# Keeping bf16 copies of the weights in device memory for the second batch element

**Profile.** The page is one execution under the profiler, slowest core; times in us unless marked ns, Lnnn a source line. Parts: engine busy times, 40 slices in busy tenths (PEclk is TensorE's granted clock), DMA queues, the critical chain, the costliest instruction groups (busy, mean ns, idle before and its releaser), DMA issues.

```text
span 10295.8 us, 78525 instructions; the slowest of 8 cores (10220.9 to 10295.8 us)
## 1 busy us (share of the span) xinstructions
PE 6092.8 (59%) x21410; PEld 2216.0 (22%) x21410; DVE 2571.1 (25%) x4239; ACT 2175.6 (21%) x4678; POOL 469.7 (5%) x436
## 2 busy tenths in 40 slices
PE   4566556555556666645746565556555666566457
PEld 2111111111222222211221111111112222222113
DVE  1323332333233210011213323332332332100112
ACT  1122212221142311111212122212221423121112
POOL 1000000000000000011010000000000000000110
PEclk9666666666777776656876666666667777766568
DMA  3000000000331222344230000000003312223442
GB/s 111 7 9 6 7 9 9 7 7 3 121 134 58 73 88 89 98 155 154 111 110 7 9 9 7 7 9 9 7 1 121 135 58 74 88 88 98 155 154 110
DMA packets 195249, 645.15 MB, mean 63 GB/s; under 512 B 18127, under 2 KB 18128, under 8 KB 178424
## 3 DMA queue, kind: packets, MB, share of 16 engines
q1 hardware_dynamic: 181016, 556.24, 16.8%
q10 hardware_dynamic: 13824, 83.89, 2.0%
HBM read 556.17 MB, written 83.89 MB: 62 GB/s over the span
## 4 chain that ended last, share of the span: by engine, by line
PE 44%; DVE 20%; DMA 19%; ACT 9%; issue 8%; DVEq 1%; ACTq 0%; SPq 0%
PE pb L286 44%; DMA AR<-W 9%; ACT AR L297 6%; DVE AR L579 4%; DVE AR L580 4%; DVE AR L278 2%; DMA AR<-x 2%; DMA AR<-xT 2%; DMA AR<-wo 1%; DMA AR<-x1sp 1%; ACT AR L295 1%; DMA out<-AR 1%; DMA x1sp<-AR 1%; DVE AR L347 1%; DVE AR L982 1%
## 5 line engine op out<-in xcount | busy, mean ns | idle before, releaser
L286 PE MATMUL pb<-AR 128*128 128x512 bf16 (+6 forms) x21410 | 6092.8, 426 | 4170.3 <-DVE AR L580 908.6
L286 PEld LDWEIGHTS pb<-AR 128*128 128x128 bf16 (+2 forms) x21410 | 2216.0, 113 | 8046.6 <-issue 6900.2
L297 ACT ACTIVATE AR<-pb 128x128 bf16<-128x128 f32 (+3 forms) x3360 | 1195.7, 420 | 3276.0 <-PE pb L286 3222.4
L278 POOL CAST AR<-AR 128x1024 bf16<-128x1024 f32 x432 | 469.5, 1087 | 9497.8 <-PE pb L286 4484.1
L278 DVE CAST AR<-AR 128x1024 bf16<-128x1024 f32 x432 | 298.8, 692 | 1464.0 <-DMA AR<-W 880.4
L579 DVE RECIPROCAL AR<-pb 1x512 f32<-1x512 f32 x128 | 428.3, 3346 | 242.4 <-PE pb L286 242.4
L524 DVE TENSOR_TENSOR AR<-AR 128x128 bf16<-128x128 bf16 x512 | 115.3, 225 | 1455.2 <-ACT AR L297 780.4
L580 DVE RECIPROCAL AR<-pb 1x512 f32<-1x512 f32 x128 | 420.1, 3282 | 0.0
L339 ACT ACTIVATE AR<-pb 64x512 bf16<-64x512 f32 x160 | 95.1, 594 | 1532.6 <-PE pb L286 1511.1
L297 ACT ACTIVATE AR<-AR 128x1 f32<-128x1 f32 (+4 forms) x288 | 257.1, 893 | 753.2 <-DVE AR L902 616.0
L295 ACT ACTIVATE AR<-AR 128x2048 bf16<-128x2048 f32 x96 | 183.3, 1910 | 1042.7 <-DVE AR L666 482.2
(11 more groups left out here) (43 smaller groups left out, 984.9 us busy)
## 6 DMA issues: line engine op xcount, KB each, us to landing
AR<-W SPq DMA_DIRECT2D x512, 512.0 KB, 4.4
AR<-mu_r SPq DMA_DIRECT2D x128, 512.0 KB, 4.6
AR<-xT SPq DMA_DIRECT2D x64, 512.0 KB, 4.6
AR<-wq_r SPq DMA_DIRECT2D x64, 512.0 KB, 3.7
AR<-wo SPq DMA_DIRECT2D x64, 512.0 KB, 4.6
AR<-x SPq DMA_DIRECT2D x32, 1024.0 KB, 5.6
x1sp<-AR ACTq DMA_DIRECT2D x32, 1024.0 KB, 4.1
AR<-xlnsp SPq DMA_DIRECT2D x64, 512.0 KB, 4.6
```

The costliest lines, as they stand in the source:

```text
L278: e.tensor_copy(out=d, in_=s), inc=[(csem, 1)])
L286: e.matmul(out=o, lhsT=l, rhs=r, start=s, stop=t),
L297: e.activation(out=o, in_=i, func=f, bias=bi, scale=sc)),
```

**Starting point.**

| | us |
|---|---|
| median of 2 timed runs | 10381.72 (10280.03 to 10483.41) |
| the profiled execution, time | 10297.31 |
| the profiled execution, span of its slowest core | 10295.8 |
| PE / DVE / ACT / POOL busy | 6092.8 / 2571.1 / 2175.6 / 469.7 |
| mean granted TensorE clock of that core | 0.701 |
| HBM read / written | 556.17 MB / 83.89 MB |

**Computes.**

```python
q, k, v = x @ wq, x @ wk, x @ wv               # 16 heads, 4 kv heads, rope on q and k
out = 0.5 * (softmax(causal) @ v + softmax(local window) @ v)
x = layernorm(x + out @ wo)
x_n, mu_n = l2norm(x_ln), l2norm(mu)           # x_ln = layernorm(x) * gamma + beta
logits = einsum('bnd,des->bnes', x_n, mu_n)    # 16 experts x 128 slots
dispatch, combine = softmax(logits, experts), softmax(logits, experts and slots)
slot_in  = einsum('bnd,bnes->besd', x_ln, dispatch)
h        = gelu(slot_in @ W1 + b1)             # per expert 2048 x 512
slot_out = h @ W2 + b2                         # per expert 512 x 2048
x = layernorm(x + combine @ slot_out)
```

**Change tried.** In the first element every cast half slab of a weight is also stored, as bf16, to a buffer `wbc` in device memory, by a DMA that GpSimd issues. A later cast into the same buffer waits for that store. In the second element `stream2` loads the bf16 slab with one DMA straight into its buffer, without staging and cast. xT, which differs between the elements, is streamed as before.

```diff
+    d_wbc = nc.dram_tensor("wbc", [200, 128, C], BF16, kind="Internal").ap()
...
         def dma_in(dst, src, bufname, eng="sync", sem=None):
-            p.need(eng, bufname + ".free")
+            p.need(eng, bufname + ".free", bufname + ".wc")
...
-        def stream2(dram_ap, dst_bf, nm):
+        def stream2(dram_ap, dst_bf, nm, cache=True):
+            if cache and cmode[0] == 1:
+                sidx = wci[0]
+                wci[0] += 1
+                rsem = WCSEM.get(nm) or (
+                    "D_wbcrw" if nm.startswith("wob") else "D_wbcrk")
+                p.need("sync", nm + ".free")
+                p.op("sync", lambda e, d=dst_bf, s=d_wbc[sidx]: e.dma_start(out=d, in_=s),
+                     inc=[(rsem, 16)])
+                tk = {rsem: p.c(rsem)}
+                p.set_tok(nm + ".rdy", **tk)
+                return tk
...
-                p.need(ceng, f"wst{sl}.rdy", nm + ".free")
+                p.need(ceng, f"wst{sl}.rdy", nm + ".free", nm + ".wc")
                 p.op(ceng, lambda e, d=dst_bf[:, hf * 1024:(hf + 1) * 1024], s=wst[sl]:
                      e.tensor_copy(out=d, in_=s), inc=[(csem, 1)])
                 p.mark(f"wst{sl}.free", csem)
                 toks[csem] = p.c(csem)
+                if cache:
+                    wsem = WWSEM.get(nm, "D_wbws")
+                    p.wait("gpsimd", csem, p.c(csem))
+                    p.op("gpsimd", lambda e, d=d_wbc[sidx][:, hf * 1024:(hf + 1) * 1024],
+                         s=dst_bf[:, hf * 1024:(hf + 1) * 1024]: e.dma_start(out=d, in_=s),
+                         inc=[(wsem, 16)])
+            if cache:
+                wsem = WWSEM.get(nm, "D_wbws")
+                p.set_tok(nm + ".wc", **{wsem: p.c(wsem)})
...
+            cmode[0] = 1 if el > 0 else 0
+            wci[0] = 0
...
+            if cmode[0] == 0 and p.c("D_wbws"):
+                p.wait("gpsimd", "D_wbws", p.c("D_wbws"))
+                p.op("gpsimd", lambda e: e.engine_nop(), inc=[("Pq", 1)])
+                p.set_tok("wkvwc.done", Pq=p.c("Pq"))
+            p.need("vector", "wkvwc.done")
             for h in (HEADS if phases >= 2 else []):
```

More of the change, by code:

```diff
@@ L246, in build_program @@
         rr = [0]
+        wci = [0]
+        cmode = [0]
+        WCSEM = {"wsbF0": "D_wbcr0", "wsbF1": "D_wbcr1", "wsbq": "D_wbcrq"}
+        WWSEM = {"wsbF0": "D_wbw0", "wsbF1": "D_wbw1", "wsbq": "D_wbwq"}
         def dma_in(dst, src, bufname, eng="sync", sem=None):
             sem = sem or ("D_" + bufname)
-            p.need(eng, bufname + ".free")
+            p.need(eng, bufname + ".free", bufname + ".wc")
             p.op(eng, lambda e, d=dst, s=src: e.dma_start(out=d, in_=s),
@@ L259, in dma_out @@
             return p.c(sem)
-        def stream2(dram_ap, dst_bf, nm):
+        def stream2(dram_ap, dst_bf, nm, cache=True):
[10 more added lines that the diff above has]
+                return tk
+            sidx = wci[0] if cache else None
+            if cache:
+                wci[0] += 1
             three_d = len(dram_ap.shape) == 3
@@ L423, in build_program @@
             for cc in range(NCH):
-                stream2(d_xT[el, cc * 128:(cc + 1) * 128, :], xTv[cc], f"xT{cc}")
+                stream2(d_xT[el, cc * 128:(cc + 1) * 128, :], xTv[cc], f"xT{cc}",
+                        cache=False)
             if a0stop < 2:
                 continue
+            allt = {}
             for nm, dsrc, slabs in (("wk", d_wk, wkb_slab), ("wv", d_wv, wvb_slab)):
+                tks = {}
                 for q in range(4):
                     ap = dsrc[q * 512:(q + 1) * 512, :].rearrange("(a p) n -> p a n", p=128)
-                    stream2(ap, slabs[q], f"{nm}{q}")
-                p.set_tok(nm + ".rdy", Pq=p.c("Pq"), V=p.c("V"))
+                    tks.update(stream2(ap, slabs[q], f"{nm}{q}"))
+                allt.update(tks)
+                p.set_tok(nm + ".rdy", **tks)
+            if cmode[0] == 1:
+                p.set_tok("wk.rdy", **allt)
             if a0stop < 3:
```

**Estimate beforehand.** The prediction took weight streaming to be bound by serial waits through two small staging buffers (load, cast, next load). About 315 us won less 150 us paid takes 165 us off 10297, giving 10130 us, range 9960 to 10310.

**Outcome.** Run time went down by 2.6%.

The changed kernel took 10080.45 us (median of 11 runs, 10023.7 to 10201.15) and the kernel before 10338.82 us beside it (median of 10 runs); the ratio is 0.9738, with a 95% interval of 0.9702 to 0.9773. It is faster by 2.6%. The profiled execution of the changed kernel took 10092.31 us.

What follows compares the result with a forecast made beforehand.

Steps and rivals of the forecast that it cites:

- 315 us won in the second element: Second element: halved bytes and dropped casts and staging of weights were to save about 315 us together.
- The net of 165 us: Whole kernel: second element's savings less first element's cost were to take 165 us off 10297 us.
- "Within 2%": Whole kernel: a time within 2% of the kernel before, given a chance of 0.50.
- W1, forecast as 125 us: Second element, experts' first matrix: one load exposed, about 10.2 us per expert instead of 18, saving 125 us.
- W2, forecast as 100 us: Second element, experts' second matrix: about 17 us per expert instead of 23.4, saving 100 us.
- wo, forecast as 55 us: Second element, output weights: 16 direct loads of 1.6 to 2.9 us each, saving about 55 us.
- wk and wv, forecast as 25 us: Second element, K and V weights: direct loads without staging and cast, saving 25 us.
- The cast at each head: Second element, attention: one cast of 0.7 us per head dropped, saving 11 us.
- The cost of the first element: First element: stores and added waits cost 1 us for each of 152 slabs, 150 us.
- The strongest rival: First element: each of 152 slabs held 4.6 us, losing 700 us, about 10680 us; slower by over 2% had 0.13.

**Why the prediction was right.**

The prediction was 10130 us, within 9960 to 10310, by 315 us won in the second element and 150 us paid in the first; the kernel took 10080.45 us against 10338.82, a ratio of 0.9738 (0.9702 to 0.9773). The sign and the mechanism were right. The net of 165 us was too small: the stages of the traces show 375 us won and 141 us paid, 234 net, and the error lies in the winnings. That the time came within 50 us of the forecast is in part luck: the forecast started from the profiled 10297 us, and the kernel before had a median of 10339. "Within 2%" had been given 0.50, and what happened, faster by over 2%, 0.37.

The main cause is that in the second element fewer and shorter landings of weights stand one behind another on the chain of waits, because the weights no longer pass through the ring of two small buffers. Before, a staged load had to land (4.4 us), be cast (0.7 or 1.05 us) and free its buffer before the next was issued, and so the experts' second matrix (W2) took 374 us and the first (W1) 732 us; with direct loads of half the bytes they take 237 and 614 us. Two runs take the two parts of this alone. With direct loads and every slab loaded a second time beside them, so with the bytes of before, W2 took 274 and W1 656 us: 176 of the 255 us stay although the DMA engines moved 251 GB/s in W2, against 182 before. With half the bytes through the ring of before, W2 took 269 and W1 673 us: 164 of the 255 us stay. Either alone gives about two thirds there, and they overlap. The output weights (wo), 110 us before, took 83 us with half the bytes through the ring and 42 us with direct loads; attention gained nothing from the bytes alone. That kernel as a whole took 10295.46 us, no measurable gain (0.9932 to 1.0005), as it also paid the first element's stores and 42 us of longer attention at a lower clock. With direct loads in W1 and W2 alone the kernel took 10201.68 us, so the rest of the gain, some 90 us by the ratios (0.9828 against 0.9738) and 120 by the medians, lies in wo, attention and the loads at the start.

- W1, forecast as 125 us by one load exposed instead of three: right, 118 us. One load of 4.0 us stands on the chain, behind the second slab's products and not behind the first's, where it was put.
- W2, forecast as 100 us: 137 us. The forecast of 17 us per expert was mis-sized: it counted five groups of products of 1.88 us on the chain, 3 us of load, and so 4.6 us for ScalarE's copies, a figure that none of its rows gives. There are four groups (3.6 and 3.7 us for two each); the third slab's products run while the last slab is still on its way. With a load of some 4.3 us and copies of 2.8 us an expert takes 237.1 / 16 = 14.8 us.
- wo, forecast as 55 us by 1.6 to 2.9 us per slab: 68 us. Slabs issued back to back landed faster than the lower bound, within some 24 us for 16 on six of the cores, or 1.5 us each, and 29 us on the other two.
- wk and wv, forecast as 25 us: 10 us before the first product, and some 13 us behind it. The 25 us are about 3 us for each of the 8 slabs, as if all stood ahead of the first product. Before, only wk's 4 did, and wv's were loaded beside K's products: the first product stood 119.5 us after the element's start, 40 loads of 3.0 us. The changed kernel marks wk as loaded only with the loads of all 8 slabs, `p.set_tok("wk.rdy", **allt)`, and the first product stands at 110.1 us. From there on TensorE's waits for the last operation of rope came to 220 us instead of 233 to 234 on every core: one wait of 8 to 9 us is gone, for a rope that stood behind four casts of wv in VectorE's order. This is read from the two traces; direct loads with a wait for wk alone weren't tried.
- The cast at each head, forecast as 0.7 us and 11 us in all: attention gained 45 us by the median of the cores, and 61 us on the four with the higher clock. This is the term that was misread most. The cast's own 0.7 us was taken, but its place in VectorE's order made TensorE wait for the three operations ahead of it as well, 2.78 us at each of the 15 changes of heads, 42 us in all, nearly all of which is gone. With direct loads for W1 and W2 alone, so with wq staged and cast again, the gap was 2.78 us again and attention as long as before at the same clock; with a shorter copy (0.42 instead of 0.69 us) in the cast's place the gap was 2.51 us at most of them. Of the other 19 us some 13 are the waits for rope that were just named; the rest is not explained.
- The cost of the first element, forecast as 150 us by 1 us for each of 152 slabs: 141 us, with 65, 62 and 14 us in W1, W2 and wo, 0.9 to 1.0 us per slab. Three reasons were given: the bytes, casts that wait for stores, and GpSimd's wait for VectorE's cast. In W2 the first held. Casts waited for stores for at most 10 us there. With stores cut to 2 KB, GpSimd waited for VectorE's cast nearly as long as ever (113 against 124 us in W2) and W2 took 376 us instead of 435: it is the stores' bytes, which lengthen a load of W from 4.4 to 5.3 us. In W1 GpSimd's wait may be worth 5 us (by the run with small stores) or 20 to 44 us (by the run that issues one store later) of the 65; the runs leave it open. The Trainium skill, "DMA: Bandwidth & Descriptors", section "Issuing engines are not separate DMA queues", says that DMAs issued by ScalarE, SyncE or GpSimd run on the same 16 DMA engines and interleave. The trace agrees, with loads of SyncE's queue slowed by GpSimd's stores (5.3 against 4.4 us).
- The strongest rival, a whole transfer held per slab and 10680 us, did not happen, because a store has two slabs' time to land before its buffer is cast into again: in W2 a store took 5.3 us to land and two slabs took 13.6 us. With the store of VectorE's half issued one cast later it did in part: each cast then waited for a store, and W2 of the first element took 616 us.

**What to carry to other kernels.**

Where a load is staged, cast and only then followed by the next, count the serial landings and their length: either fewer of them or shorter ones gave about 100 of W2's 137 us, and both together not twice as much. A cast of 0.7 us can stand for a wait of 2.8 us through the operations ahead of it in its engine's order, so look for the engine's idle time that ends on it. Spending stores in one pass to save loads in a later one costs what the stores add to the landing of the loads beside them, here 0.9 to 1.0 us per slab against 1.8 to 2.1 us won per slab in W1 and W2.

**What the runs showed of the hardware that was not expected.**

The direct loads of wo, issued within 9 us, kept all 16 DMA engines of the slowest core busy, and moved more than the 325 GB/s that the prediction had put as their full rate (182 GB/s at a share of 0.56). A window within them, in the changed kernel (core 0, columns as in the windows of W2):

```profile
7893.00:7911.00 18.00, 0.00 (x0) 0.00 (x0) 0.00 (x0) 0.00 (x0) 0.00 (x0) 0.50 1.00 392
```

392 GB/s is 1.34 us for each slab of 512 KB: the share of busy time at a low load did not scale up to the rate at a high one. Nor does a share near 1 stand for one rate. In the 18 us that begin 2 us after a core's first load of wo, six cores moved 384 to 405 GB/s; cores 4 and 5, which began within 2 us of each other by their own clocks, moved 303 and 324, at shares of 0.98 and 0.99. In the run with the deferred store these two began 5 us apart and moved 349 and 306. That two cores slow each other is a guess from this; no run tried it. A DMA that GpSimd issues kept GpSimd busy for 0.58 us. A store of 256 KB landed after 5.0 us, and one of 2 KB, in the run with small stores, after 3.8 us: three quarters of a store's time to landing were there without its bytes.
